# Loading two input slabs by partition halves instead of by rows and transpose

**Profile.** The page is one execution under the profiler, slowest core; times in us unless marked ns, Lnnn a source line. Parts: engine busy times, 40 slices in busy tenths (PEclk is TensorE's granted clock), DMA queues, the critical chain, the costliest instruction groups (busy, mean ns, idle before and its releaser), DMA issues.

```text
span 103.6 us, 1890 instructions
## 1 busy us (share of the span) xinstructions
PE 97.7 (94%) x620; PEld 86.4 (83%) x620; DVE 74.6 (72%) x194; ACT 49.8 (48%) x107; POOL 33.6 (32%) x60
## 2 busy tenths in 40 slices
PE   6999999989999999999999999999999999999930
PEld 6999896979997789887888888999988888899920
DVE  0455598999999989996841899999923014798980
ACT  0516997336288970177316932643204163721630
POOL 5005329539881069670600007005000040000540
PEclk9999999999999999999999999999999999999997
DMA  2999999900000000000000000000200002400066
GB/s 33 276 366 427 403 399 387 331 32 0 9 0 3 0 0 0 0 0 6 0 0 0 0 0 0 3 0 6 101 0 0 0 0 82 171 6 28 23 206 199
DMA packets 5465, 9.06 MB, mean 87 GB/s; under 512 B 464, under 2 KB 3408, under 8 KB 5456
## 3 DMA queue, kind: packets, MB, share of 16 engines
q1 hardware_dynamic: 4448, 6.77, 18.3%
q10 hardware_dynamic: 1008, 2.18, 5.9%
HBM read 6.85 MB, written 2.10 MB: 86 GB/s over the span
## 4 chain that ended last, share of the span: by engine, by line
PE 71%; DMA 10%; DVE 9%; SPq 2%; POOL 2%; issue 1%; ACT 1%; DVEq 0%; POOLq 0%; ACTq 0%
PE p_ring L1068 33%; PE p_ring L1120 11%; DMA XX<-xx 10%; PE p_ring L1147 9%; PE p_ring L1129 5%; PE p_slab L1046 4%; PE p_scores L993 2%; PE p_slab L1035 1%; PE p_slab L1036 1%; DVE X L782 1%; DVE st L679 1%; PE p_slab L1171 1%; PE p_scores L1171 1%; DVE st L617 1%; PE p_probsT L1011 1%
## 5 line engine op out<-in xcount | busy, mean ns | idle before, releaser
L457 ACT ACTIVATE gate<-p_ring,bias 128x512 f32<-128x512 f32 x24 | 16.4, 691 | 27.7 <-PE p_ring L1129 21.0
L1068 PE MATMUL p_ring<-HT_hi,W_lo 128*128 128x512 f32 (+1 forms) x56 | 15.7, 364 | 0.0
L1068 PE MATMUL p_ring<-HT_hi,W_hi 128*128 128x512 f32 (+1 forms) x56 | 15.7, 369 | 0.0
L1068 PE MATMUL p_ring<-HT_lo,W_hi 128*128 128x512 f32 (+1 forms) x56 | 14.8, 363 | 0.0
L1068 PEld LDWEIGHTS p_ring<-HT_hi,W_lo 128*128 128x128 f32 x56 | 9.8, 188 | 1.7
L1068 PEld LDWEIGHTS p_ring<-HT_lo,W_hi 128*128 128x128 f32 x56 | 9.6, 188 | 1.4
L1068 PEld LDWEIGHTS p_ring<-HT_hi,W_hi 128*128 128x128 f32 x56 | 9.1, 189 | 1.3 <-issue 0.2
L717 DVE SCALAR_TENSOR_TENSOR add<-gate 128x512 f32<-128x512 f32 x8 | 5.5, 687 | 5.4 <-ACT gate L457 5.4
L340 POOL TENSOR_TENSOR U_lo<-U,U_hi 128x256 fp32r<-128x256 f32 x8 | 6.2, 803 | 9.4 <-ACT U_hi L487 6.2
L737 DVE SCALAR_TENSOR_TENSOR C_lo<-C,C_hi 128x512 fp32r<-128x512 f32 x8 | 5.4, 683 | 4.2 <-ACT C_hi L466 4.2
L360 POOL TENSOR_TENSOR XX<-head,XX 128x512 f32<-128x512 f32 x2 | 2.6, 1296 | 17.8 <-ACT head L472 17.8
(11 more groups left out here) (146 smaller groups left out, 228.1 us busy)
## 6 DMA issues: line engine op xcount, KB each, us to landing
X<-x SPq DMA_DIRECT2D x2, 512.0 KB, 10.2
XX<-xT SPq DMA_DIRECT2D x2, 512.0 KB, 6.9
out<-XX SPq DMA_DIRECT2D x3, 256.0 KB, 2.2
out<-X SPq DMA_DIRECT2D x3, 256.0 KB, 2.2
XX<-xx ACTq DMA_DIRECT2D x2, 256.0 KB, 6.4
XX<-xx SPq DMA_DIRECT2D x2, 256.0 KB, 6.1
XX<-xx SPq DMA_DIRECT2D x1, 512.0 KB, 10.3
XX<-xx ACTq DMA_DIRECT2D x1, 512.0 KB, 10.4
```

Source lines behind the costliest of these rows:

```text
L457: nc.scalar.activation(gate[:, q, oc], p_ring[n % RING][:], ACT.Tanh, bias=bias[:, c:c + 1], scale=1.0 if q == 2 else 0.5).then_inc(s_act, 1)
L1068: last = mm(bank[:, half(h)], w[:, k, q, oc * P:(oc + 1) * P], ht[:, STEPS * g + t, k, half(h)], start=(start and k == 0), stop=(stop and ...
```

**Timings so far.**

| | before |
|---|---|
| median of 3 runs, us | 104.99 |
| lowest, highest, us | 104.83, 105.17 |
| profiled execution: its time, us | 105.29 |
| profiled execution: span, us | 103.6 |
| TensorE matmul busy, us (share of the span) | 97.7 (94%) |
| VectorE busy, us | 74.6 (72%) |
| ScalarE busy, us | 49.8 (48%) |
| DMA packets, MB | 5465, 9.06 |

**Computes.**

```python
# x: (2, 1024, 256), ctx: (2, 77, 256), all float32
def attention(x, ctx, W, b):                     # x is the layernorm of the input
    t = einsum('bqh,oh->bqo', ctx, W) + b
    p = softmax(einsum('bph,bqh->bpq', x, t), axis=-1)
    return relu(einsum('bpq,bqh->bph', p, ctx) @ W.T + b)
x = x + attention(layernorm(x), ctx, W, b)
xn = layernorm(x)                                # then two recurrent steps over the batch axis
for xt in xn:
    c = sigmoid(xt @ wf.T + c @ uf.T + bf) * c + sigmoid(xt @ wi.T + c @ ui.T + bi) * tanh(xt @ wc.T + c @ uc.T + bc)
x = x + tanh(xn @ wo.T + c @ uo.T + bo)
```

**Patch.** Before, the queue of SyncE loads the rows of each half of slab 0 and that of ScalarE the transpose, over all 128 partitions. Of slab 1, SyncE's queue loads the first half of the slab (rows and transpose) and ScalarE's the second. After, SyncE's queue loads partitions 0 to 63 and ScalarE's partitions 64 to 127, rows and transpose together. Slab 0 is still loaded in two halves; slab 1 is loaded whole by each queue. Bytes, order of the issues and issue count stay as they were. One semaphore counts both queues' transfers, and readers wait for 32 where they waited for 16.

```diff
+HALF = P // 2
...
-        l_x = {(s, h): sem(f"l_x{s}_{h}") for s, h in ((0, 0), (0, 1), (1, 0), (1, 1), (2, 0), (3, 0))}
-        l_xT = {n: sem(f"l_xT{n}") for n in ("0_0", "0_1", 2, 3)}
+        l_x = {(s, h): sem(f"l_x{s}_{h}") for s, h in ((0, 0), (0, 1), (1, 0), (2, 0), (3, 0))}
+        l_xT = {n: sem(f"l_xT{n}") for n in (2, 3)}
...
             for h in range(2):
-                sp.dma_start(XX[:, 0, h, 0], xx[:, 0, h, 0]).then_inc(l_x[0, h], 16)
+                sp.dma_start(XX[0:HALF, 0, h], xx[0:HALF, 0, h]).then_inc(l_x[0, h], 16)
             sp.dma_start(U[:, 0, 0:GATES], uT[:, 0, 0:GATES]).then_inc(l_u[0], 16)
-            sp.dma_start(XX[:, 1, 0], xx[:, 1, 0]).then_inc(l_x[1, 0], 16)
+            sp.dma_start(XX[0:HALF, 1], xx[0:HALF, 1]).then_inc(l_x[1, 0], 16)
...
             for h in range(2):
-                act.dma_start(XX[:, 0, h, 1], xx[:, 0, h, 1]).then_inc(l_xT[f"0_{h}"], 16)
+                act.dma_start(XX[HALF:, 0, h], xx[HALF:, 0, h]).then_inc(l_x[0, h], 16)
             act.dma_start(U[:, 1, 0:GATES], uT[:, 1, 0:GATES]).then_inc(l_u[1], 16)
-            act.dma_start(XX[:, 1, 1], xx[:, 1, 1]).then_inc(l_x[1, 1], 16)
+            act.dma_start(XX[HALF:, 1], xx[HALF:, 1]).then_inc(l_x[1, 0], 16)
...
             def stats1(s, h):
-                dve.wait_ge(l_x[s, h if s < STEPS else 0], 16)
+                dve.wait_ge(l_x[s, h if s == 0 else 0], 32 if s < STEPS else 16)
...
             def scores(s, a=0, b=TILES):
-                if s == 0:
-                    pe.wait_ge(l_xT[f"0_{a // 2}"], 16)
-                elif s == 1:
-                    pe.wait_ge(l_x[1, 0], 16)
-                    pe.wait_ge(l_x[1, 1], 16)
+                if s < STEPS:
+                    pe.wait_ge(l_x[s, a // 2], 32)
                 else:
                     pe.wait_ge(l_xT[s], 16)
```

**Effect.** Change in run time: +9.5%.

| | before | after |
|---|---|---|
| median, us (4 runs each) | 104.91 | 115.89 |
| lowest, highest, us | 104.69, 105.17 | 114.23, 116.20 |
| ratio, 95% interval | | 1.0952 [1.0833, 1.1071] |
| profiled execution: its time, us | 105.29 | 116.19 |
| profiled execution: span, us | 103.6 | 114.5 |

A forecast was written before the change was run, and what follows sets the result against it. TensorE was taken to limit the whole span, the input stream the stretch changed. Slab 1's statistics 0.2 us earlier, against 0.1 us for both queues, were netted to about -0.15: 104.99 - 0.15 = 104.85 us, range 104.3 to 105.5.

The forecast's parts named there:

- What bounds the stretch: At the input stream: the chain that ended last begins with slab 1's load, landing at 12.94 us; its gain or loss passes on.
- The rate of the stream: Input loads: doubled contiguous runs move slab 0's 1.05 MB at 416 instead of 368 GB/s, an estimated 0.3 us gained.
- U: left out as a loser: U's load: lands about 0.3 us earlier, little of it usable, as ScalarE waited only 0.4 us for U.
- Waiting for both queues: Statistics of slab 1: they now need both queues' transfers where the first half needed one alone, costing 0.1 us.
- The forecast's own sum: Whole kernel: statistics of slab 1 0.2 us earlier, 0.1 us against, net about -0.15 us, giving 104.85 us.
- The rival: Input loads: queues drift or an 8 KB run delays slab 1 by 0.5 us, about 105.5 us; chance of over 0.3% slower 0.27.

**Why the prediction was wrong.**

The forecast was 104.85 us, hardly a change; measured were 115.89. The main cause is that each queue writes one contiguous half of the partitions (0 to 63, 64 to 127). That lowers the rate of the whole input stream, slab 1 lands 4.3 us late and U (the recurrent weights, loaded ahead of it) 2.3 and 3.3, and after idling for them TensorE runs at half of its clock for about 20 us. With the same transfers on even and odd partitions instead, the kernel took 105.42 us, 10.5 of the 11.0 us less.

- **What bounds the stretch: right.** The prediction said that the kernel's chain begins with the load of slab 1 and passes on what that gains or loses. With slab 0 alone loaded by halves, slab 1 landed 1.04 us later, the gate matmuls began 1.05 us later, and the kernel took 106.28 us instead of 104.84. That held only while the clock did: in the changed kernel the chain goes from slab 1 straight into TensorE's scores at the low clock, and with slab 1 alone by halves it begins with U.
- **The rate of the stream: this step failed.** The prediction took the GB/s to depend on the run length alone, read 416 GB/s for runs of 3 and 4 KB and 368 with shorter ones, and gave slab 0 a gain of 0.3 us. Both figures came from transfers over all 128 partitions, and the change takes just that away. Nor was either the rate with slab 0 in flight: 250 GB/s from 4 to 6 us. Measured were 319 GB/s from 8 to 10 us where there had been 416. In a kernel that does nothing but load, 1.05 MB by halves took 7.2 to 7.4 us from issue to landing at runs of 2, 4 and 8 KB, and 5.0 us over all partitions at 4 KB. The kernel by halves with the old run lengths took 116.08 us, so the longer runs are not what costs the time.
- **U: left out as a loser.** U was expected 0.3 us earlier. It was in flight together with the halves, and TensorE waited 2.6 us for it and ScalarE 3.9 us. With slab 1 alone by halves, U on ScalarE's queue landed 12.3 us behind its issue instead of 8.4, though it is ahead of slab 1 in that queue.
- **Waiting for both queues: too small.** 0.1 us was allowed. When each queue has one half they land 2.3 us apart with nothing else in flight (5.1 and 7.4 us), and 2.7 us apart for slab 1 in the changed kernel (14.5 and 17.2). The forecast's own sum is also off by a little: 0.2 us gained less 0.1 lost is 0.1, and it took 0.15.
- **The rival: right in kind, far off in size.** The prediction named "each queue writes only half of the partitions" as the strongest way to a slower kernel, at 0.5 us. Slab 1 landed 4.3 us later.
- **The clock: not in the sum at all.** With TensorE's 2.6 us gap filled by matmuls without use, three of five executions took 107.90 to 108.63 us at a mean clock of 0.989 to 1.0. So of the 11.0 us lost, about 3.7 are late loads and 7.3 the low clock, from the medians 108.63 and 115.89; by the ratios to the kernel before it is 3.5 and 6.5 of 10.0. Two of the five took 113.90 and 114.19 us, with the clock down after a later gap. With that gap left open and slab 1 by halves, all twelve executions of three kernels ran at 0.924 or less. So the idle time has its part in the low clock. Why the clock falls in some executions and not in others is open: it also fell in one of ten executions with even and odd partitions (112.67 us at 0.917) and in one of four with slab 0 alone by halves (113.53 us at 0.904), each 7.3 us above the others' median, and in the profiles of these kernels TensorE waited only 0.7 and 0.5 us for U. In the chain of waits the 16 score matmuls of slab 1 went from 1.98 to 3.70 us. A forecast of a few tenths of a microsecond had no room for a step that starts once the loads are late enough.

The Trainium skill states in SBUF — State Buffer, "Door 1: The DMA port swizzle", that partitions 0 to 63 reach 8 of the 16 ports by which DMA writes, no more than 0 to 31 do, and partitions 64 to 127 the other 8. The runs agree: one queue alone took 5.0 us for 0.52 MB of partitions 0 to 63 and 5.1 us for 1.05 MB of all, 105 against 206 GB/s, both with runs of 8 KB. Two queues with one half each, at once, took 7.4 us and not 5.0. So the halves overlapped only in part; that is measured, and why is open. The same skill says in DMA: Bandwidth & Descriptors, "Why a DMA increments its semaphore by 16 and not by 1", that a transfer is spread over up to 16 engines by its slowest dimension; by that, all 16 engines would work on one half's 8 ports. No run here shows which engine writes which partition. Nor does one separate the partitions written from the part of the array in HBM that is read for them: in every run the two changed together.

**What to carry to other kernels.**

When a load is split over two queues, let each queue write over the whole range of partitions: split along the free dimension (104.91 us here), or take every second partition (105.42), but not one contiguous half each (115.89). A rate read from the trace was no guide here once the partitions of a transfer changed, so such a change needs its own measurement; a small kernel with the loads alone showed it, 7.4 us against 5.0. Before a change to early loads, look for how much lateness TensorE can take before it idles: behind a gap of 2.6 us the low clock cost here about twice what the late loads cost. Look also at every execution's time and clock and not at the median alone, since the clock can go down in a few of them.

**What was not expected of the hardware.**

- Transfers can delay one that was issued before them: U on ScalarE's queue went from 8.4 to 12.3 us to landing when slab 1 alone, behind it on both queues, was loaded by halves, while U on SyncE's queue took 8.4 us (8.2 before). The DMA share stayed near 1.0 while the rate fell to 256 GB/s (stretch; its length; TensorE matmul, weight load, VectorE, ScalarE, GpSimd; granted clock, DMA share, GB/s):

```profile
10.40:13.00 2.60, 0.44 (x4) 0.29 (x3) 1.50 (x9) 2.42 (x7) 1.59 (x3) 1.00 1.00 256
13.00:15.60 2.60, 0.92 (x6) 0.95 (x6) 0.00 (x0) 1.05 (x2) 0.00 (x0) 0.86 0.99 277
```

  A busy share near 1 did not mean full rate here: in the kernel before, 416 GB/s went with 1.03.
- Of two equal halves issued at once with nothing else in flight, that of SyncE's queue landed after 5.1 us, as if it were alone (5.0), and that of ScalarE's queue after 7.4.
- One queue alone moved 1.05 MB over all partitions in 5.1 us with runs of 8 KB and in 6.4 with runs of 4 KB, while partition halves took 5.0 us with either.
- The clock, once down, stayed at 0.50 while TensorE was busy nearly all the time, from 16 to 34 us of the changed kernel.
